# A mixture of experts behind a graph network: the tiles of the last stage with 128 rows in place of 256

## The chip, the core and the metric

The kernel runs on one core of a Trainium2 chip, in one launch. The core has five engines with a queue of their own: TensorE (PE, the matrix array), VectorE (DVE), ScalarE (ACT), GpSimd (POOL) and SyncE (SP, which here only issues transfers). They meet through semaphores: an instruction waits until a counter has reached a number. The metric is the device time of one execution in microseconds; lower is better.

## The reference

There are 16 graphs of 512 nodes with 128 features. A layer norm and a graph network (two convolutions, a distance matrix that weighs messages, a gated update) give a new state for each node. Then each node goes through the two best of eight experts:

```python
xn = (x - mu) * jax.lax.rsqrt(var + EPS) * gamma + beta
logits = jnp.einsum('bsd,de->bse', xn, Wr) + br
top_vals, top_idx = jax.lax.top_k(logits, K)          # K = 2 of E = 8
w = jax.nn.softmax(top_vals, axis=-1)
...
for e in range(E):
    h = jax.nn.gelu(jnp.einsum('bsd,dh->bsh', xn, W1[e]) + b1[e], approximate=False)
    y_e = jnp.einsum('bsh,hd->bsd', h, W2[e]) + b2[e]
    y = y + y_e * w_full[..., e, None]
return x + y
```

Everything is float32; the hidden width is 256.

## The kernel before, in words

The graphs are taken one after the other. The nodes of the first 14 graphs are routed: POOL scatters each node's normalized row, its two weights and its row number into a table `routed` in memory, sorted by expert. A tile is 256 rows of one expert: SP loads its rows (`xt`) and the expert's weights (`w_t`, 392 KB), PE transposes the rows (`turn`, one transpose for each 128 rows), ACT and DVE split them into a high and a low part, PE makes the hidden products (`hidden`, six products for the two halves of the hidden width), ACT applies gelu, PE makes the second product (`second`: a bias product and four products in full float32), DVE weighs the rows (`weigh`), and POOL adds them into `out` with two indirect transfers of 128 rows each.

From the sixth graph on, four tiles run beside each graph: 44 streamed tiles, numbers 0 to 43. They take only full tiles. What is left of the 14 graphs, 3072 rows, runs after the last graph, in the tail of the program: 19 tiles, numbers 44 to 62, which is enough for whatever the eight experts' remainders are; tiles past the last real one work on a region of dummy rows. The last two graphs aren't routed but go through all eight experts: 32 dense items of 256 rows, whose results DVE adds up in SBUF. `last_items` mixes the two kinds: five tiles, then one or two dense items for each tile, and the dense items that remain.

In the tail every engine runs over that list with a lead or a lag. At step i PE transposes the tile of item i + 2, makes the hidden products of item i + 1 and the second product of item i. PE works strictly in this order, so a tile whose rows haven't come holds up everything behind it.

The loads of the tail stand in SP's queue in the order of `loads_in_order`, each tile five tiles ahead. Tiles 44 to 49 wait until the adds of tile n - 6 have landed, so tile 49 waits for the last streamed add; later ones wait until the add of tile n - 6 has begun (`add_begun`). An add waits for its weighed rows and, so that two experts' adds to the same row don't meet, until all adds before the run of its expert have landed. The count for that comes from a table `t_run` that DVE works out beside the last graph, together with each tile's first row and expert (`table_steps`, `LAST` entries). POOL reads it into registers, one `value_load` for each tile, in two halves (`load_starts`, called at lines 1078 and 1083) between the adds of streamed tiles 41, 42 and 43.

Of the kernel before, what the change touches and what calls it, by code (L numbers as in the profile page):

```python
# [7 lines left out]
F32 = mybir.dt.float32  # L8
# [7 lines left out]
P = 128  # L16
# [27 lines left out]
TILES = ROUTED * NODES * TOP // TILE + EXPERTS - 1  # L44
STREAMED = SLOTS * (GRAPHS - FIRST)
LAST = TILES - STREAMED
# [51 lines left out]
C_TRI8 = C_STEP + LAST  # L98
# [36 lines left out]
def constants():  # L135
    c = np.zeros((P, CCOLS), np.float32)
    c[:, C_ID:C_ID + P] = np.eye(P)
    c[:, C_TRI:C_TRI + P] = np.triu(np.ones((P, P)), 1)
    for i in range(SPACE):
        c[[2 * SPACE + i, 3 * SPACE + i], C_DU] = -1.0  # L140
        c[[SPACE + i, 3 * SPACE + i], C_DV] = -1.0
        c[2 * 32 + SPACE + i, C_DU] = -1.0
        c[3 * 32 + SPACE + i, C_DV] = -1.0
    c[:, C_IOTA:C_IOTA + EXPERTS] = np.arange(EXPERTS)
    c[:, C_IOTA + EXPERTS] = EXPERTS
    c[:, C_BASE:C_BASE + EXPERTS] = np.arange(EXPERTS) * REGION
    c[:, C_START:C_START + EXPERTS] = np.arange(EXPERTS) * REGION // P
    c[:, C_TID:C_TID + NT] = np.arange(P)[:, None] + P * np.arange(NT) - NODES
    c[:, C_STEP:C_STEP + LAST] = np.arange(LAST) * TILE
    c[:, C_TRI8:C_TRI8 + 64] = np.tril(np.ones((8, 8))).reshape(-1)  # L150
    c[:, C_OH:C_OH + 64] = np.eye(8).reshape(-1)
    for e in range(EXPERTS):
        c[[e, B2_LO + e], C_SEL + e] = 1.0
    return c


def pad_rows():

    r = np.zeros((LAST * TILE, ROW), np.float32)
    r[:, R_ID] = (TOKENS + np.arange(LAST * TILE)).astype(np.uint32).view(np.float32)  # L160
    return r


def gnn_moe(nc, x, x_t, adj_t, weights, vectors, consts, pads, routed, w_all, out):
# [4 lines left out]
    with ExitStack() as ctx:  # L169
# [9 lines left out]
        with ExitStack() as early:  # L179
            def once(name, shape, dt=F32):  # L180
# [97 lines left out]
        y_last = [tile[:, t, h * TILE:(h + 1) * TILE].rearrange("p (t d) -> p t d", t=TT)  # L278
                  for tile in (adj, ex) for t in range(NT) for h in range(NODES // TILE)]
        y_last += [x_ln[:, t:t + TT, :] for t in range(0, NT, TT)]  # L280
        y_last += [gh[:, 0:TILE].rearrange("p (t d) -> p t d", t=TT)]
        ids = sb("ids", [P, LAST, TT], U32)

# [150 lines left out]
        def _(sp):  # L434
# [22 lines left out]
            def tile_loads(j, at, e):  # L457
                sp.dma_start(xt[j][:], routed[bass.ds(at, TILE), :].rearrange("(t p) c -> p t c", p=P)).then_inc(
                    xt_in[j], 16)
                sp.dma_start(w_t[j][:].bitcast(F32), w_all[bass.ds(e, 1), :, :].rearrange("e p h -> p (e h)")).then_inc(  # L460
                    w_in[j], 16)

            def choice(table, i):
                at = sp.value_load(t_start[table][0:1, i:i + 1], min_val=0, max_val=DUMMY + (LAST - 1) * TILE)
                e = sp.value_load(t_expert[table][0:1, i:i + 1], min_val=0, max_val=EXPERTS - 1)
                return at, e
# [8 lines left out]
            def iteration(g, tail, more, moe):  # L475
# [48 lines left out]
                if d == ROUTED - 1:  # L524

                    sp.wait_ge(tab_step, TAB_STEPS * (ROUTED - 1 - TAB_FIRST) + 2)
                    for e in range(EXPERTS):
                        at = sp.value_load(t_pad[0:1, e:e + 1], min_val=e * REGION, max_val=e * REGION + TOKENS)
                        sp.dma_start(routed[bass.ds(at, TILE), :], pads[0:TILE, :]).then_inc(pads_stored, 16)
# [10 lines left out]
            def last_loads(n):  # L540
                at, e = choice(2, n - STREAMED)
                if n < STREAMED + LANDED:
                    sp.wait_ge(added, 16 * TT * (n - LANDED + 1))
                else:
                    sp.wait_ge(add_begun, n - LANDED - STREAMED + 1)
                if n >= STREAMED + RING:
                    sp.wait_ge(pe_y, number[n - RING] + 1)
                    sp.wait_ge(own_done, n - RING + 1)
                tile_loads(n % RING, at, e)
# [13 lines left out]
            sp.wait_ge(added, 16 * TT * (STREAMED + LAST))  # L563

        @block.tensor
        def _(pe):
# [43 lines left out]

            def turn(n, j, loads, s=0, free=1):
# [6 lines left out]
            def hidden_products(psum, w, x_h, x_l):  # L618
                for h in range(HALVES):
                    half = psum[:, h * TILE:(h + 1) * TILE]  # L620
                    pe.matmul(half, w[:, h * P:(h + 1) * P], x_h, start=True, stop=False)  # L621
                    pe.matmul(half, w[:, h * P:(h + 1) * P], x_l, start=False, stop=False)
                    last = pe.matmul(half, w[:, (2 + h) * P:(3 + h) * P], x_h, start=False, stop=True)  # L623
                last.then_inc(pe_h, 1)

            def hidden(n, j, loads, m=None):
# [5 lines left out]
                hidden_products(HID[bank_set(m)], w_t[j], xT_h[n % 2][:], xT_l[n % 2][:])  # L632

            def dense_hidden(m, q, e, u, k):
# [4 lines left out]
                hidden_products(HID[bank_set(m)], wd[k % DENSE_BUFFERS], xd_h[q][:, cols], xd_l[q][:, cols])  # L639

            def second(m, w):

                rows_of = YO[bank_set(m)][:, 0:TILE]
# [3 lines left out]
                pe.matmul(rows_of, w[:, X_SEL:X_SEL + 1].broadcast_to([P, P]), b2_r[:, :, :].rearrange("p t d -> p (t d)"),  # L647
                          start=True, stop=False)
                for t in range(TT):
                    for h in range(HALVES):  # L650
                        last = pe.matmul(rows_of[:, t * P:(t + 1) * P], ge[m % 2][:, h, t * P:(t + 1) * P],  # L651
                                         w[:, X_W2 + h * P:X_W2 + (h + 1) * P].bitcast(F32), start=False,
                                         stop=(t == TT - 1 and h == HALVES - 1))
# [161 lines left out]
            for i in range(-2, len(items)):  # L815
# [9 lines left out]
                if 0 <= i < len(items):  # L825
                    item = items[i]
                    second(item[0], w_t[item[2]] if is_tile(item) else wd[item[4] % DENSE_BUFFERS])
# [8 lines left out]
        def _(act):  # L836
# [8 lines left out]
            def turned(n, s=0, before=None):  # L845
# [4 lines left out]
                nc.scalar.copy(xT_h[n % 2][:], XT[s][:, 0:TILE]).then_inc(xT_hi, 1)  # L850

            def gelu(m, w):
# [3 lines left out]
                for h in range(HALVES):  # L856
                    last = nc.scalar.activation(ge[m % 2][:, h, :], HID[bank_set(m)][:, h * TILE:(h + 1) * TILE], ACT.Gelu,  # L857
# [135 lines left out]
            for i in range(-2, len(items)):  # L993
# [3 lines left out]
                if i + 1 >= 0 and i + 1 < len(items):  # L997
                    item = items[i + 1]
                    if is_tile(item):
                        act.wait_ge(w_in[item[2]], item[3])  # L1000
                        gelu(item[0], w_t[item[2]])
# [15 lines left out]
        def _(pool):  # L1017
# [13 lines left out]
            def load_starts(a, b):  # L1031

                for i in range(a, b):
                    run_starts.append(pool.value_load(t_run[0:1, i:i + 1], min_val=16 * TT * STREAMED,
                                                      max_val=16 * TT * (STREAMED + LAST)))

            def last_add(n, m):
# [71 lines left out]
        def _(dve):  # L1109
# [163 lines left out]
            def table_steps(d, tiles, table):  # L1273
# [14 lines left out]
                def count():  # L1288
                    step(nc.vector.tensor_scalar(t_c[:], COUNTS[0:1, :], float(TILE - 1) if every else 0.0, None,
                                                 ALU.add), wait=every)  # L1290
                    if every:
                        step(nc.vector.tensor_scalar(t_pad[:], t_c[:], -float(TILE - 1), None, ALU.add), wait=False)

                def tables(beside):
# [5 lines left out]
                    steps = cst[0:1, C_STEP:C_STEP + tiles]  # L1300
                    oh, ends = t_oh[:, 0:tiles, :], t_le[:, 0:tiles, :]
                    step(nc.vector.tensor_scalar(t_q[:], t_c[:], -TILE, None, ALU.bitwise_and), beside=beside)
# [45 lines left out]
            def tile_lo(n, s=0):  # L1348
                dve.wait_ge(xT_hi, n + 1)
                nc.vector.tensor_tensor(xT_l[n % 2][:], XT[s][:, 0:TILE], xT_h[n % 2][:].bitcast(F32),  # L1350
                                        ALU.subtract).then_inc(xT_split, 1)

            def own_weight(n, j, loads):
                dve.wait_ge(w_in[j], loads)
                dve.wait_ge(xt_in[j], loads)
                nc.vector.tensor_tensor(pick_w[n % 4][:], xt[j][:, :, R_W:R_W + EXPERTS],
                                        over(w_t[j][:, X_OH:X_OH + EXPERTS].bitcast(F32), 1, [P, TT, EXPERTS]),
                                        ALU.mult).then_inc(own_step, 1)
                dve.wait_ge(own_step, n + 1)
                nc.vector.tensor_reduce(own_w[n % 4][:], pick_w[n % 4][:], AX.X, ALU.add).then_inc(own_done, 1)  # L1360

            def take_places(n, j, loads):
                dve.wait_ge(xt_in[j], loads)
                nc.vector.tensor_copy(ids[:, n - STREAMED, :], xt[j][:, :, R_ID].bitcast(U32))

            def weigh(n, m=None):
# [4 lines left out]
                nc.vector.tensor_tensor(y, YO[bank_set(m)][:, 0:TILE].rearrange("p (t d) -> p t d", t=TT),  # L1371
                                        over(own_w[n % 4][:], 2, [P, TT, P]), ALU.mult).then_inc(y_done, 1)
# [325 lines left out]
```

## Time and profile before

| what | us |
|---|---|
| median of 3 runs | 607.22 (607.19 to 608.03) |
| the profiled execution | 605.61 |
| span of its profile | 603.8 |
| PE busy | 586.2 (97% of the span) |
| VectorE, ScalarE, POOL busy | 480.4, 368.3, 338.5 |

The span runs from the first instruction to the last; all times of rows are microseconds from its start. PE is busy nearly throughout, and the chain of waits ends on POOL. The tail of the program begins near 496 us, when the last graph's own matmuls are done, and takes about 107 us.

### The profile page before, as it was taken

How to read it: one execution, taken by the hardware profiler on the slowest of the kernel's cores; microseconds unless marked ns; L12 is line 12 of the kernel's file. 1: busy time of each engine (PE TensorE's matmuls, PEld its weight loads, DVE VectorE, ACT ScalarE, POOL GpSimd, SP SyncE). 2: the span in 40 equal slices, each digit the busy share in tenths (PEclk: the TensorE clock that was granted, in tenths of full speed). 3: DMA queues.
4: the chain of work that ended last, by engine and by line, in shares of the span. 5: the costliest groups of instructions: out<-in, count | busy, mean ns of one | idle time of the engine just before them, and what ended most of it. 6: DMA issues, size and time to landing. Idle time of an engine off the chain costs nothing. (4 is left out here: it accounts for less than half of the span.)

```text
span 603.8 us, 12898 instructions
## 1 busy us (share of the span) xinstructions
PE 586.2 (97%) x3936; PEld 516.8 (86%) x3936; DVE 480.4 (80%) x2014; ACT 368.3 (61%) x733; POOL 338.5 (56%) x249
## 2 busy tenths in 40 slices
PE   8999999999999999999999999999999999999995
PEld 6878878787879797979898989889897969999995
DVE  7989889897988888898989798979888875653432
ACT  4664637465758584848485766767575744655542
POOL 2000505233358686777676767868676855555775
PEclk9999999999999999999999999999999998999999
DMA  8524472835466768576565665756667676666854
GB/s 294 203 76 169 156 231 69 314 99 185 113 199 148 222 136 229 129 203 137 176 162 154 154 175 148 185 144 160 155 138 215 178 165 130 155 156 149 230 83 82
DMA packets 85860, 99.72 MB, mean 165 GB/s; under 512 B 7520, under 2 KB 62560, under 8 KB 85472
## 3 DMA queue, kind: packets, MB, share of 16 engines
q1 hardware_dynamic: 64064, 82.37, 43.9%
q0 software_dynamic: 21728, 16.53, 17.1%
q8 instruction: 32, 0.52, 0.4%
q14 instruction: 36, 0.29, 0.1%
HBM read 74.95 MB, written 30.39 MB: 174 GB/s over the span
## 5 line engine op out<-in xcount | busy, mean ns | idle before, releaser
L1024 POOL DMA_INDIRECT out<-y_t,xt x88 | 158.2, 1798 | 85.0 <-DMA out<-y_t,xt 48.2
L1059 POOL DMA_INDIRECT routed<-row,at_u x112 | 118.0, 1054 | 137.8 <-DVE at_u L1268 106.4
L570 PE MATMUL C<-cv_h,w_hi 128*128 128x256 f32 (+1 forms) x432 | 129.1, 299 | 2.6 <-ACT tz L937 1.0
L571 PE MATMUL C<-cv_l,w_hi 128*128 128x256 f32 (+1 forms) x432 | 123.4, 286 | 0.0
L572 PE MATMUL C<-cv_h,w_lo 128*128 128x256 f32 (+1 forms) x432 | 123.3, 285 | 0.0
L570 PEld LDWEIGHTS C<-cv_h,w_hi 128*128 128x128 f32 x432 | 81.7, 189 | 5.5 <-ACT tz L937 2.9
L571 PEld LDWEIGHTS C<-cv_l,w_hi 128*128 128x128 f32 x432 | 81.5, 189 | 0.9
L572 PEld LDWEIGHTS C<-cv_h,w_lo 128*128 128x128 f32 x432 | 81.4, 189 | 0.7
L761 PE MATMUL G<-ex,msg_t 128*128 128x512 f32 x128 | 57.7, 593 | 0.0
L651 PE MATMUL Y<-w_t,ge 128*128 128x128 f32 x424 | 56.0, 275 | 0.0
L651 PEld LDWEIGHTS Y<-w_t,ge 128*128 128x128 f32 x424 | 52.0, 192 | 3.1 <-issue 2.6
L857 ACT ACTIVATE ge<-H,w_t 128x256 f32<-128x256 f32 x106 | 44.4, 470 | 8.6 <-PE H L623 4.8
L1350 DVE TENSOR_TENSOR xT_l<-H,xT_h 128x256 fp32r<-128x256 f32 x53 | 22.2, 418 | 33.5 <-ACT xT_h L850 33.5
L761 PEld LDWEIGHTS G<-ex,msg_t 128*128 128x128 f32 x128 | 23.1, 190 | 23.0 <-issue 23.0
L1483 DVE TENSOR_TENSOR ex<-ex,adj 128x512 f32<-128x512 f32 x64 | 39.8, 679 | 0.0
L570 PE MATMUL G<-xlT_h,w_hi 128*128 128x512 f32 x96 | 38.2, 397 | 0.6 <-DVE xlT_l L1199 0.6
L572 PE MATMUL G<-xlT_h,w_lo 128*128 128x512 f32 x96 | 38.0, 395 | 0.0
L571 PE MATMUL G<-xlT_l,w_hi 128*128 128x512 f32 x96 | 37.8, 394 | 0.0
L969 ACT ACTIVATE tr<-G,dv 128x512 f32<-128x512 f32 x16 | 11.0, 688 | 41.8 <-PE G L572 41.8
L1045 POOL DMA_INDIRECT out<-adj,ids x16 | 24.9, 1555 | 20.7 <-issue 17.7
L621 PE MATMUL H<-xT_h,w_t 128*128 128x256 f32 x106 | 32.2, 303 | 2.2 <-DVE xT_l L1350 2.2
L965 ACT CAST cv_h<-G 128x512 fp32r<-128x512 f32 x16 | 9.4, 586 | 36.4 <-PE G L761 36.4
(273 smaller groups left out, 1627.0 us busy)
## 6 DMA issues: line engine op xcount, KB each, us to landing
w_t<-w_all SPq DMA_DIRECT2D x63, 392.0 KB, 3.7
adj<-adj_t SPq DMA_DIRECT2D x16, 1024.0 KB, 5.8
xt<-routed SPq DMA_DIRECT2D x63, 144.0 KB, 2.7
wd<-w_all SPq DMA_DIRECT2D x11, 392.0 KB, 4.3
x_ln<-x SPq DMA_DIRECT2D x16, 256.0 KB, 2.8
x_res<-x_t SPq DMA_DIRECT2D x16, 256.0 KB, 6.2
out<-x SPq DMA_DIRECT2D x15, 256.0 KB, 3.9
w_all<-w_s SPq DMA_DIRECT2D x1, 3136.0 KB
```

Of the source, the lines that this page charges most:

```text
L570: pe.matmul(psum, hi(w), rhs_h, start=start, stop=False)
L571: pe.matmul(psum, hi(w), rhs_l, start=False, stop=False)
L572: return pe.matmul(psum, lo(w), rhs_h, start=False, stop=stop)
L621: pe.matmul(half, w[:, h * P:(h + 1) * P], x_h, start=True, stop=False)
L651: last = pe.matmul(rows_of[:, t * P:(t + 1) * P], ge[m % 2][:, h, t * P:(t + 1) * P], w[:, X_W2 + h * P:X_W2 + (h + 1) * P].bitcast(F32), ...
L761: last = pe.matmul(G0[:], msg_t[:, j, :], ex[:, j, :], start=(j == 0), stop=(j == NT - 1))
L857: last = nc.scalar.activation(ge[m % 2][:, h, :], HID[bank_set(m)][:, h * TILE:(h + 1) * TILE], ACT.Gelu, bias=w[:, X_B1 + h:X_B1 + h + 1] ...
L1024: nc.gpsimd.indirect_dma_start(out=out, out_offset=bass.IndirectOffsetOnAxis(ap=xt[j][:, t, R_ID:R_ID + 1].bitcast(U32), axis=0), in_=y_t[ ...
L1045: nc.gpsimd.indirect_dma_start(out=out, out_offset=bass.IndirectOffsetOnAxis(ap=ids[:, i, t:t + 1], axis=0), in_=y_last[i][:, t, :], in_of ...
L1059: nc.gpsimd.indirect_dma_start(out=routed, out_offset=bass.IndirectOffsetOnAxis(ap=ats_u[d % 2][:, n:n + 1], axis=0), in_=rows[d % 2][:, n ...
L1350: nc.vector.tensor_tensor(xT_l[n % 2][:], XT[s][:, 0:TILE], xT_h[n % 2][:].bitcast(F32), ALU.subtract).then_inc(xT_split, 1)
L1483: nc.vector.tensor_tensor(ex[:, j, :], ex[:, j, :], adj[:, j, :], ALU.mult).then_inc(a_prod, 1)
```

## The change

The tail's tiles have 128 rows: one transpose, hidden products 128 columns wide, a second product of a bias product and two products, and one indirect add. The number of tiles follows from the rows left: 112 blocks of 128 rows in all, less 88 streamed, plus 7 for remainders, is 31 in place of 19, and there are 31 adds in place of 38. The streamed tiles stay as they are. `last_items` gives one dense item after each tile from the fifth on, in place of one or two. The tables on DVE, the padding rows and the buffers for the results follow the new count.

```diff
-TILES = ROUTED * NODES * TOP // TILE + EXPERTS - 1
 STREAMED = SLOTS * (GRAPHS - FIRST)
-LAST = TILES - STREAMED
+LAST = ROUTED * NODES * TOP // P - TT * STREAMED + EXPERTS - 1
+ADDS = TT * STREAMED + LAST
...
-                    for entry in dense[k:k + 1 + n % 2]:
+                    for entry in dense[k:k + 1]:
...
-            def tile_loads(j, at, e):
-                sp.dma_start(xt[j][:], routed[bass.ds(at, TILE), :].rearrange("(t p) c -> p t c", p=P)).then_inc(
-                    xt_in[j], 16)
+            def tile_loads(j, at, e, blocks=TT):
+                sp.dma_start(xt[j][:, 0:blocks, :], routed[bass.ds(at, blocks * P), :].rearrange(
+                    "(t p) c -> p t c", p=P)).then_inc(xt_in[j], 16)
...
-                row_transposes(XT[s], xt[j], TT).then_inc(pe_xtT, 1)
+                row_transposes(XT[s], xt[j], blocks_of(n)).then_inc(pe_xtT, 1)
...
-                hidden_products(HID[bank_set(m)], w_t[j], xT_h[n % 2][:], xT_l[n % 2][:])
+                rows = blocks_of(n) * P
+                hidden_products(HID[bank_set(m)], w_t[j], xT_h[n % 2][:, 0:rows], xT_l[n % 2][:, 0:rows], rows)
...
-                for t in range(TT):
+                for t in range(blocks):
                     for h in range(HALVES):
                         last = pe.matmul(rows_of[:, t * P:(t + 1) * P], ge[m % 2][:, h, t * P:(t + 1) * P],
...
-                for t in range(TT):
-                    nc.gpsimd.indirect_dma_start(
-                        out=out, out_offset=bass.IndirectOffsetOnAxis(ap=ids[:, i, t:t + 1], axis=0),
-                        in_=y_last[i][:, t, :], in_offset=None, compute_op=ALU.add).then_inc(added, 16)
+                nc.gpsimd.indirect_dma_start(
+                    out=out, out_offset=bass.IndirectOffsetOnAxis(ap=ids[:, i, 0:1], axis=0),
+                    in_=y_last[i][:, 0, :], in_offset=None, compute_op=ALU.add).then_inc(added, 16)
...
-                    steps = cst[0:1, C_STEP:C_STEP + tiles]
+                    steps = cst[0:1, C_STEP_LAST:C_STEP_LAST + LAST] if every else cst[0:1, C_STEP:C_STEP + SLOTS]
```

On PE, around the fifth tile of the tail and the first dense item, the order before is this (`xt` are a tile's rows, `xT` its transposed parts, `xd` a dense graph's, `w_t` and `wd` their weights, `ge` the gelu, H, G and Y banks of PSUM):

```order
L647 MATMUL G<-b_r,w_t 128x256 [waits y_done,gelu_done]
L651 MATMUL G<-w_t,ge 128x128 x4
L621 MATMUL G<-xd_h,wd 128x256 [waits gelu_done,wd_in0,xd_split]
L622 MATMUL G<-xd_l,wd 128x256
L623 MATMUL G<-xd_h,wd 128x256
L621 MATMUL G<-xd_h,wd 128x256
L622 MATMUL G<-xd_l,wd 128x256
L623 MATMUL G<-xd_h,wd 128x256
L647 MATMUL Y<-b_r,w_t 128x256 [waits y_done,gelu_done]
L651 MATMUL Y<-w_t,ge 128x128 x4
L589 MATMUL G<-cst,xt 128x128 [waits xT_split,xt_in1]
L589 MATMUL G<-cst,xt 128x128
```

And the same place on PE in the changed kernel:

```order
L652 MATMUL G<-b_r,w_t 128x128 [waits y_done,gelu_done]
L656 MATMUL G<-w_t,ge 128x128 x2
L590 MATMUL H<-cst,xt 128x128 [waits xT_split,xt_in1]
L625 MATMUL G<-xd_h,wd 128x256 [waits gelu_done,wd_in0,xd_split]
L626 MATMUL G<-xd_l,wd 128x256
L627 MATMUL G<-xd_h,wd 128x256
L625 MATMUL G<-xd_h,wd 128x256
L626 MATMUL G<-xd_l,wd 128x256
L627 MATMUL G<-xd_h,wd 128x256
L652 MATMUL Y<-b_r,w_t 128x128 [waits y_done,gelu_done]
L656 MATMUL Y<-w_t,ge 128x128 x2
L625 MATMUL H<-xT_h,w_t 128x128 [waits gelu_done,w_in1,xT_split]
```

The transpose of tile 49 (it waits for `xt_in1`) has moved from behind the first dense item's hidden products and the fifth tile's second product to ahead of both, and is one instruction in place of two.

On POOL, at the end of its queue, the last of the register loads of `t_run`, the two adds of streamed tile 43 and the adds of the tail stand like this before:

```order
L1034 TENSOR_LOAD t_run
L1034 ISA x2
L1024 DMA out<-y_t,xt 13056x128 [waits added,y_done]
L1024 DMA out<-y_t,xt 13056x128
L1045 DMA out<-adj,ids 13056x128 [waits y_done,added,pads_stored,out_set0,out_set1]
L1045 DMA out<-adj,ids 13056x128
L1045 DMA out<-adj,ids 13056x128 [waits y_done,added]
L1045 DMA out<-adj,ids 13056x128
```

In the changed kernel, on POOL at the same place:

```order
L1043 TENSOR_LOAD t_run
L1043 ISA x2
L1033 DMA out<-y_t,xt 12160x128 [waits added,y_done]
L1033 DMA out<-y_t,xt 12160x128
L1053 DMA out<-adj,ids 12160x128 [waits y_done,added,pads_stored,out_set0,out_set1]
L1053 DMA out<-adj,ids 12160x128 [waits y_done,added] x15
L1053 DMA out<-ex,ids 12160x128 [waits y_done,added] x15
```

Each tile of the tail has one add in place of two, and each add now has a wait of its own. The register loads ahead of these rows are 9 before the adds of tile 42 and 10 before those of tile 43; they become 15 and 16.

## Rows read from the trace of the kernel before

**Rows 1.** The page's chain that ended last, by line.
```profile
POOL out L1045 3%; POOLq L169 0%; POOLq L1043 0%
```

**Rows 2.** Timelines of PE, POOL and SP's queue: start, duration, instruction; the last ones.
```profile
595.97 1.05 PE L651 MATMUL Y<-wd,ge 128*128 128x128 f32 x8
597.03 1.55 POOL L1045 DMA_INDIRECT out<-gh,ids  x1 [0.30 <-issue]
597.77 0.39 SPq L560 DMA_DIRECT2D out<-x  x1
```

**Rows 3.** A window in the middle of the tail: busy time of each engine, granted clock.
```profile
core 0: us, PE busy (x) PEld busy (x) DVE busy (x) ACT busy (x) POOL busy (x), PEclk, DMA share, GB/s
540.00:550.00 10.00, 9.56 (x84) 9.28 (x82) 3.99 (x16) 5.22 (x13) 5.08 (x4) 1.00 0.56 136
```

**Rows 4.** Timeline of PE, bias products of three items in a row.
```profile
558.66 0.28 PE L647 MATMUL G<-b_r,w_t 128*128 128x256 f32 x1
...
560.59 0.28 PE L647 MATMUL Y<-b_r,wd 128*128 128x256 f32 x1
...
562.28 0.28 PE L647 MATMUL G<-b_r,wd 128*128 128x256 f32 x1
```

**Rows 5.** Timeline of PE, inside one step: hidden products, bias product, next hidden product.
```profile
535.19 0.28 PE L622 MATMUL H<-xd_l,wd 128*128 128x256 f32 x1
...
535.78 0.28 PE L647 MATMUL G<-b_r,w_t 128*128 128x256 f32 x1
...
536.70 0.36 PE L621 MATMUL G<-xT_h,w_t 128*128 128x256 f32 x1
```

**Rows 6.** Timeline of PE, the router's product with 32 columns and the next product.
```profile
459.60 0.26 PE L772 MATMUL C<-pre,ones_r 128*128 128x32 f32 x1
459.71 0.49 PE L570 MATMUL G<-cv_h,w_hi 128*128 128x512 f32 x1
```

**Rows 7.** The line of the register loads on POOL's queue: all, one window, the next.
```profile
L1034 POOLq TENSOR_LOAD <-t_run x19: 282/291/508, 489.4 to 500.6; - x19
...
L1034 POOLq TENSOR_LOAD <-t_run x1: 297/297/297, 494.1 to 494.1; - x1
...
L1034 POOLq TENSOR_LOAD <-t_run x1: 291/291/291, 495.7 to 495.7; - x1
```

**Rows 8.** Timeline of POOL, the adds of tiles 42, 43 and 44.
```profile
495.43 1.55 POOL L1024 DMA_INDIRECT out<-y_t,xt  x1 [2.75 <-DVE y_t L1371]
...
502.19 1.55 POOL L1024 DMA_INDIRECT out<-y_t,xt  x1 [3.19 <-issue]
...
508.30 1.56 POOL L1045 DMA_INDIRECT out<-adj,ids  x1 [2.69 <-DVE adj L1371]
510.16 1.55 POOL L1045 DMA_INDIRECT out<-adj,ids  x1 [0.30 <-issue]
```

**Rows 9.** SP's queue, loads of tiles 49 and 50; time from issue to landing.
```profile
507.56 0.39 SPq L458 DMA_DIRECT2D xt<-routed  x1
...
509.78 0.39 SPq L458 DMA_DIRECT2D xt<-routed  x1
...
DMA to landing us min/median/max: 2.2/3.1/3.8
```

**Rows 10.** Timeline of PE, first tile, first dense item, transpose of tile 49.
```profile
499.08 0.40 PE L621 MATMUL H<-xT_h,w_t 128*128 128x256 f32 x1 [2.21 <-DVE xT_l L1350]
...
509.81 0.37 PE L621 MATMUL G<-xd_h,wd 128*128 128x256 f32 x1
...
511.60 0.38 PE L589 MATMUL G<-cst,xt 128*128 128x128 f32 x2
```

**Rows 11.** Windows at the head of the tail, columns as in Rows 3.
```profile
501.00:503.00 2.00, 2.00 (x12) 2.00 (x12) 0.81 (x4) 1.40 (x5) 0.81 (x1) 0.57 0.56 114
503.00:505.00 2.00, 2.00 (x20) 2.00 (x20) 0.76 (x5) 0.99 (x4) 1.69 (x2) 1.00 0.82 201
```

**Rows 12.** Timeline of DVE, one of the table's longer instructions.
```profile
477.80 0.33 DVE L1318 TENSOR_TENSOR t_of<-t_oh,t_f 1x171 f32<-1x171 f32 x1
```

**Rows 13.** Timeline of PE, its longest wait in the tail.
```profile
529.43 0.36 PE L621 MATMUL G<-xd_h,wd 128*128 128x256 f32 x1 [0.84 <-issue]
```

More of the change, by code:

```diff
@@ L97 @@
 C_STEP = C_TID + NT
-C_TRI8 = C_STEP + LAST
+C_STEP_LAST = C_STEP + SLOTS
+C_TRI8 = C_STEP_LAST + LAST
 C_OH = C_TRI8 + EXPERTS * EXPERTS
@@ L274, in gnn_moe @@
         ats_u = [sb(f"at_u{i}", [P, NT * 2], U32) for i in range(2)]
[L278 to L282, printed above, removed]
+        y_last = [tile[:, t, h * P:(h + 1) * P].unsqueeze(1)
+                  for tile in (adj, ex) for t in range(NT) for h in range(NODES // P)]
+        ids = sb("ids", [P, LAST, 1], U32)
         t_c = sb("t_c", [1, EXPERTS], I32)
@@ L463, in choice @@
             def choice(table, i):
-                at = sp.value_load(t_start[table][0:1, i:i + 1], min_val=0, max_val=DUMMY + (LAST - 1) * TILE)
+                at = sp.value_load(t_start[table][0:1, i:i + 1], min_val=0, max_val=DUMMY + (TAKEN - TILE if table < 2 else (LAST - 1) * P))
                 e = sp.value_load(t_expert[table][0:1, i:i + 1], min_val=0, max_val=EXPERTS - 1)
@@ L562, in _ @@
                 sp.wait_ge(out_set[i], 16 * GRAPHS // 2)
-            sp.wait_ge(added, 16 * TT * (STREAMED + LAST))
+            sp.wait_ge(added, 16 * ADDS)
         @block.tensor
@@ L615, in turn, with hidden_products @@
                     pe.wait_ge(xT_split, n + 1 - free)
-                row_transposes(XT[s], xt[j], TT).then_inc(pe_xtT, 1)
-            def hidden_products(psum, w, x_h, x_l):
+                row_transposes(XT[s], xt[j], blocks_of(n)).then_inc(pe_xtT, 1)
+            def hidden_products(psum, w, x_h, x_l, rows):
                 for h in range(HALVES):
-                    half = psum[:, h * TILE:(h + 1) * TILE]
+                    half = psum[:, h * TILE:h * TILE + rows]
                     pe.matmul(half, w[:, h * P:(h + 1) * P], x_h, start=True, stop=False)
@@ L638, in dense_hidden, with second @@
                 cols = slice(u * TILE, (u + 1) * TILE)
-                hidden_products(HID[bank_set(m)], wd[k % DENSE_BUFFERS], xd_h[q][:, cols], xd_l[q][:, cols])
-            def second(m, w):
-                rows_of = YO[bank_set(m)][:, 0:TILE]
+                hidden_products(HID[bank_set(m)], wd[k % DENSE_BUFFERS], xd_h[q][:, cols], xd_l[q][:, cols], TILE)
+            def second(m, w, blocks=TT):
+                rows_of = YO[bank_set(m)][:, 0:blocks * P]
                 pe.wait_ge(gelu_done, m + 1)
@@ L646, in second @@
                     pe.wait_ge(y_done, m if m <= STREAMED else m - 1)
-                pe.matmul(rows_of, w[:, X_SEL:X_SEL + 1].broadcast_to([P, P]), b2_r[:, :, :].rearrange("p t d -> p (t d)"),
+                pe.matmul(rows_of, w[:, X_SEL:X_SEL + 1].broadcast_to([P, P]), b2_r[:, 0:blocks, :].rearrange("p t d -> p (t d)"),
                           start=True, stop=False)
-                for t in range(TT):
+                for t in range(blocks):
                     for h in range(HALVES):
@@ L652, in second @@
                                          w[:, X_W2 + h * P:X_W2 + (h + 1) * P].bitcast(F32), start=False,
-                                         stop=(t == TT - 1 and h == HALVES - 1))
+                                         stop=(t == blocks - 1 and h == HALVES - 1))
                 last.then_inc(pe_y, 1)
@@ L826, in _ @@
                     item = items[i]
-                    second(item[0], w_t[item[2]] if is_tile(item) else wd[item[4] % DENSE_BUFFERS])
+                    if is_tile(item):
+                        second(item[0], w_t[item[2]], 1)
+                    else:
+                        second(item[0], wd[item[4] % DENSE_BUFFERS])
                 if i == AT_SUM:
@@ L849, in turned, with gelu @@
                     act.wait_ge(pe_h, n - 1 if before is None else before + 1)
-                nc.scalar.copy(xT_h[n % 2][:], XT[s][:, 0:TILE]).then_inc(xT_hi, 1)
-            def gelu(m, w):
+                rows = TILE if n < STREAMED else P
+                nc.scalar.copy(xT_h[n % 2][:, 0:rows], XT[s][:, 0:rows]).then_inc(xT_hi, 1)
+            def gelu(m, w, rows=TILE):
                 act.wait_ge(pe_h, m + 1)
@@ L856, in gelu @@
                 for h in range(HALVES):
-                    last = nc.scalar.activation(ge[m % 2][:, h, :], HID[bank_set(m)][:, h * TILE:(h + 1) * TILE], ACT.Gelu,
+                    last = nc.scalar.activation(ge[m % 2][:, h, 0:rows], HID[bank_set(m)][:, h * TILE:h * TILE + rows], ACT.Gelu,
                                                 bias=w[:, X_B1 + h:X_B1 + h + 1].bitcast(F32))
@@ L1000, in _ @@
                         act.wait_ge(w_in[item[2]], item[3])
-                        gelu(item[0], w_t[item[2]])
+                        gelu(item[0], w_t[item[2]], P)
                     else:
@@ L1288, in count @@
                 def count():
-                    step(nc.vector.tensor_scalar(t_c[:], COUNTS[0:1, :], float(TILE - 1) if every else 0.0, None,
+                    step(nc.vector.tensor_scalar(t_c[:], COUNTS[0:1, :], float(P - 1) if every else 0.0, None,
                                                  ALU.add), wait=every)
                     if every:
-                        step(nc.vector.tensor_scalar(t_pad[:], t_c[:], -float(TILE - 1), None, ALU.add), wait=False)
+                        step(nc.vector.tensor_scalar(t_pad[:], t_c[:], -float(P - 1), None, ALU.add), wait=False)
                 def tables(beside):
@@ L1349, in tile_lo @@
                 dve.wait_ge(xT_hi, n + 1)
-                nc.vector.tensor_tensor(xT_l[n % 2][:], XT[s][:, 0:TILE], xT_h[n % 2][:].bitcast(F32),
+                rows = TILE if n < STREAMED else P
+                nc.vector.tensor_tensor(xT_l[n % 2][:, 0:rows], XT[s][:, 0:rows], xT_h[n % 2][:, 0:rows].bitcast(F32),
                                         ALU.subtract).then_inc(xT_split, 1)
@@ L1691 @@
     args = [nc.dram_tensor(n, t.shape, F32, kind="ExternalInput").ap() for n, t in arrays.items()]
-    routed = nc.dram_tensor("routed", (DUMMY + LAST * TILE, ROW), F32, kind="Internal").ap()
+    routed = nc.dram_tensor("routed", (DUMMY + LAST * P, ROW), F32, kind="Internal").ap()
     w_all = nc.dram_tensor("w_all", (EXPERTS, P, XCOLS), F32, kind="Internal").ap()
-    out = nc.dram_tensor("out", (TOKENS + LAST * TILE, P), F32, kind="ExternalOutput").ap()
+    out = nc.dram_tensor("out", (TOKENS + LAST * P, P), F32, kind="ExternalOutput").ap()
     gnn_moe(nc, *args, routed, w_all, out)
```

31 lines of the change are left out of this document (18 added, 13 removed).

## The prediction

> **What bounds the kernel now.** Read the chain of waits on the page first. It ends on POOL, in the adds into `out` [rows 1], so at first sight the end is POOL's. Then look at the last instruction of each engine [rows 2]: the last eight matmuls start at 595.97 and end at 597.02, the last add starts at 597.03, the last store of a dense graph is issued at 597.77. Two chains reach the end together, and shortening one leaves the other. Next comes the window in the middle of the tail [rows 3]: of 10 us PE is busy for 9.56 and POOL for 5.08. The steps show the same: PE goes from one item's bias product to the next in 1.93 us where the step holds a tile's two transposes and in 1.69 where it doesn't [rows 4]. From the first dense item at 509.81 [rows 10] to 597.02 are 87.2 us. It holds 14 tile steps and 32 dense steps, the second half of the fifth tile (0.92: the bias product and eight instructions, 535.78 to 536.70 [rows 5]) and four row transposes (0.4): 14 x 1.93 + 32 x 1.70 + 1.3 = 82.7. So PE waits only 4.5 us of the tail; the largest piece is at 529.43 (0.84 by its row, 1.1 by the step's length), in the router of the last graph [rows 13]. PE is the bound of the tail, with POOL just behind it.
>
> At the head of the tail stands another chain, which decides when PE may begin: streamed tile 43 is added (502.19), both adds land, only then is the load of tile 49 issued (507.56), it lands 3.1 later, and PE transposes it at 511.60 [rows 8 to 10]. PE was 0.9 us from waiting there.
>
> **Work on PE.** A 128-row tile drops one transpose ((1.93 - 1.70) / 2 = 0.11) and two of four full-precision products (half of 0.80, which is 0.92 less the bias product: 0.40). It keeps its six hidden products and the bias product, at 128 columns in place of 256. No product of that kind with 128 columns is in the trace. At 256 columns such a product takes 0.118 (five from 535.19 to 535.78) [rows 5]; at 32 columns the next one still starts 0.11 later [rows 6], because each brings its own weight load. So I take 0.11 for 128: 7 x 0.008 = 0.05 saved. The tile step becomes 1.93 - 0.11 - 0.40 - 0.05 = 1.37. Bounds: 0.20, the price of a full-precision 128-column product (0.80 / 4) above, and 0.06, half of the 256-column price, below; the 32-column row is the nearest kind and the value I use.
>
> Half the rows thus cost 71% of the time. In the order, the five first tiles stay, then 26 tiles and 32 dense items follow: 26 x 1.37 + 32 x 1.70 + 0.5 (second half of the fifth tile, now shorter) + 0.4 = 90.9, against 82.7: **+8.2 us**. The seven blocks of rows that go do not pay for the weight loads of 12 more tiles on PE.
>
> The Trainium skill (TensorE: Matmul & The Clock Gate, section Back-to-back issue gap) gives about 81 ns for each pair of weight load and matmul at 128 columns. The 32-column pairs here took 110 ns, so the trace does not agree; by the page's figure the sum would be 26 x 7 x 0.03 = 5.5 us lower, some 616.5.
>
> **When PE may begin.** POOL reads one run start per tile into a register (`load_starts`), 19 of them before and 31 now. They stand in POOL's own queue: the first half between the adds of tiles 41 and 42, the rest between tiles 42 and 43. In the trace nine go from 489.4 to 494.1 and ten from 495.7 to 500.6 [rows 7], that is 4.9 / 9 = 0.545 each; adds 42 and 43 start at 495.43 and 502.19, 1.3 to 1.6 after the last register load began [rows 8]. They are on the path: 9 become 15 and 10 become 16. Add 42 moves by 6 x 0.545 = 3.3, add 43 by **6.5 us**. Behind add 43 wait: the load of tile 49 (it wants all streamed adds landed), the first tile's add, and through it the loads of tiles 50 on. Bounds: at least 0, if the time were only the cover of other waits (the gap before add 43 is 3.19, and gaps of POOL without register loads behind them reach 2.69 in [rows 8]); at most 12 x 0.59 = 7.1 (first batch, 4.7 / 8).
>
> The Trainium skill (DMA: Bandwidth & Descriptors, section Latency and other measured facts) puts the floor of such a load into a register at about 600 ns. By it the 12 cost 7.2 us, and the sum would be 0.7 higher. It speaks against the change as the rows do, which have 545 ns.
>
> The table itself grows on VectorE from 19 to 31 entries: seven instructions over some 171 elements, 0.33 each [rows 12], get 63% more of them. At most that is 7 x 0.21 = 1.5, at least nothing; I take half, 0.7. The weighing of tile 40 waits behind it, and with it its add; POOL's earlier work covers some of it, so I put +0.4 on POOL's chain.
>
> So tile 49's load goes out at 507.56 + 6.5 + 0.4 = 514.5 and is there at 517.6. PE is ready for it before: by itself it needs less than before for five smaller tiles, and tile 48's load, behind add 42, moves by half as much. The transpose of tile 49 now stands ahead of the first dense item's hidden products, one step earlier than before, so nothing covers the wait. PE stands where it stood at 509.81 only at 517.6: **+7.8 us**. After PE's wait of 2.21 us before 499.08 its granted clock was 0.57 up to 503, so mostly the 1.2 GHz level, and then 1.00, the 2.4 GHz level [rows 10, 11]. I expect the same after this longer wait; 4 us at half clock lose half of them: **+2.1**, with 0 as the other end.
>
> **What goes.** POOL has 31 adds for 38: 7 x 1.86 (508.30 to 510.16) = 13.0 us less, and its chain of 31 x 1.86 and about eight waits for landed adds at the starts of experts (2.7 each) is 79 us, under PE's 91. So the loads that wait for an add to begin come in time, and of PE's 4.5 us of waits only the router's 1.1 stays: **-3.4**. Tightest is tile 50: 509.78 + 6.9 + 3.1 = 519.8, wanted one pair of steps after 517.6, at 520.7; a landing of 3.8 is still in time. ScalarE and VectorE have shorter instructions per tile and stay under PE. Weight traffic grows by 12 x 392 KB in the tail, spread over 90 us, behind a lead of five tiles; I cost it at nothing, at up to 2 us if landing slows. Between a dense item's hidden products and its second half PE now has a tile's short half only, which is less cover for ScalarE's gelu; I cost it at nothing too, and allow up to 2 us.
>
> **Sum.** 8.2 + 7.8 + 2.1 - 3.4 = +14.7. The path from the last matmul to the end (603.8 - 597.02 = 6.8) now ends on the store and stays. The profiled execution, 605.61, would become 620.3; the median of the runs, 1.6 above it, 607.22 + 14.7 = 622.
>
> **Rivals.**
> - 128-column products cost as full-precision ones do, 0.20: 26 x 7 x 0.09 = 16.4 more, 638. For it: nothing between 32 and 256 columns is in the trace, and the weight load hides up to 0.1 us of a small product. Against it: the 32-column product shows no excess. 0.15.
> - POOL's register loads are covered (other gaps of POOL are as long): the 6.5 goes, and with a shorter wait part of the 2.1: about +7.2, 614.5. Against it: both adds start 1.3 to 1.6 after the last load. 0.10.
> - Faster: the products cost by their columns, 0.06, so a tile step is 1.02, and the register loads are covered too. Then 26 x 0.35 = 9.1 less on PE and 8.6 less at the head: 14.7 - 17.7 = -3.0, 604. It turns at a tile step of 1.13 us. Against it is the pace of 0.11 at 32 columns. 0.04. In between, about the old time, 0.03.
> - That the tail is POOL's, as the chain of waits says, would give 13 us back; but PE's waits are 4.5 us in all, and the sum already returns 3.4 of them.
>
> **Chances.** The forecast 0.68, its own range 614 to 629 (6.5 by its bounds nearest to it, gelu and landing up to 2 each, clock 0 to 2). With most of the second case below and much of the first above, the range is 611 to 640. A measurement of this kernel can tell 0.2% (1.2 us) from no change. Slower by more: 0.68 + 0.15 + 0.10 = 0.93; within: 0.03; faster: 0.04.
>
> **What would show it.** The 31 register loads at about 0.55 each, adds 42 and 43 near 499 and 509; tile 49's load near 514.5; PE idle for some 5 us before its transpose and at a low clock behind it; tile steps of 1.37 and pairs of 3.07; the 128-column products 0.11 apart; the chain of waits ending on PE and the last store, POOL done several us earlier. I am wrong if PE meets tile 49 without a wait, if these products run at 0.06 or 0.20, or if POOL still adds at the end.

## The result, and the profile after

The changed kernel takes 620.69 us (median of 10 runs, 619.21 to 625.59), the kernel before on the same chip 606.97 (10 runs, 604.80 to 608.03): a ratio of 1.0238, 95% interval 1.0211 to 1.0265, so 2.4% slower, 13.7 us. The forecast was 622, in a range from 611 to 640. The profiled execution of the changed kernel took 621.86, with a span of 619.2.

The lines of the changed code stand a little further down: the adds at 1024 are now at 1033, those at 1045 at 1053, the register loads at 1043, the products at 625 to 627, 652 and 656.

First the chain that ended last, by engine and by line (before: [rows 1]).

```profile
PE 15%; DMA 11%; POOL 10%; issue 6%; DVE 2%; POOLq 1%; ACT 0%; SPq 0%; DVEq 0%; ACTq 0%
DMA out<-y_t,xt 10%; POOL out L1033 7%; PE G L656 4%; PE Y L656 3%; POOL routed L1067 2%; POOLq L1043 1%; PE G L625 1%; PE G L626 1%; PE G L627 1%; PE H L627 1%; PE H L626 1%; PE G L652 1%; PE H L625 1%; DMA w_t<-w_all 1%; PE H L590 1%
```

It no longer ends on POOL. It runs back through PE's products to the adds of the streamed tiles and, between these, to the register loads. The last instructions of POOL, PE and SP's queue (before: [rows 2]):

```profile
607.01 1.55 POOL L1053 DMA_INDIRECT out<-ex,ids  x1 [0.30 <-issue]
...
614.51 1.05 PE L656 MATMUL Y<-wd,ge 128*128 128x128 f32 x8
...
616.30 0.39 SPq L561 DMA_DIRECT2D out<-x  x1
```

POOL is done 7 us before PE, and the store of a dense graph is last. The head of the tail, on POOL and its queue (before: [rows 7, 8]):

```profile
L1043 POOLq TENSOR_LOAD <-t_run x31: 282/284/503, 491.8 to 509.8; - x31
...
491.56 1.57 POOL L1033 DMA_INDIRECT out<-y_t,xt  x1 [4.19 <-DMA out<-y_t,xt]
...
501.05 1.55 POOL L1033 DMA_INDIRECT out<-y_t,xt  x1 [6.06 <-issue]
...
511.10 1.55 POOL L1033 DMA_INDIRECT out<-y_t,xt  x1 [6.64 <-DVE adj L1382]
...
517.09 1.55 POOL L1053 DMA_INDIRECT out<-adj,ids  x1 [2.58 <-DMA out<-y_t,xt]
```

The adds of tiles 42 and 43 stood 2.75 and 3.19 us behind the instruction ahead of them before; now it is 6.06 and 6.64, with 15 and 16 register loads in the gaps. The last of these begins at 509.8, 1.3 before the add. The releaser in brackets of the second gap names VectorE, but the gap is full of POOL's own loads.

What waits for them, on SP's queue and on PE (before: [rows 9, 10]), and the windows behind that wait (before: [rows 11]):

```profile
516.35 0.34 SPq L459 DMA_DIRECT2D xt<-routed  x1
...
518.32 0.48 PE L590 MATMUL H<-cst,xt 128*128 128x128 f32 x1 [3.88 <-DMA xt<-routed]
```

```profile
515.00:517.00 2.00, 0.00 (x0) 0.00 (x0) 0.11 (x1) 0.00 (x0) 0.00 (x0) 0.97 0.38 33
517.00:519.00 2.00, 0.68 (x3) 0.68 (x4) 0.00 (x0) 0.17 (x1) 1.61 (x2) 0.50 0.61 136
519.00:521.00 2.00, 2.00 (x12) 2.00 (x11) 1.19 (x8) 0.94 (x3) 1.70 (x2) 0.50 0.97 195
521.00:523.00 2.00, 2.00 (x11) 2.00 (x11) 1.58 (x11) 0.60 (x3) 1.36 (x1) 0.50 1.12 288
523.00:525.00 2.00, 2.00 (x17) 2.00 (x16) 0.43 (x3) 0.31 (x3) 0.00 (x0) 0.82 0.96 235
```

PE stands idle for 3.88 us, and behind that the granted clock is 0.50, the 1.2 GHz level, for some 5.6 us. Then a pair of a tile and a dense item in the steady part, on PE (before: [rows 4, 5]):

```profile
551.80 0.22 PE L652 MATMUL Y<-b_r,w_t 128*128 128x128 f32 x1
551.86 0.66 PE L656 MATMUL Y<-w_t,ge 128*128 128x128 f32 x4
552.28 0.31 PE L625 MATMUL H<-xT_h,w_t 128*128 128x128 f32 x1
552.42 0.28 PE L626 MATMUL H<-xT_l,w_t 128*128 128x128 f32 x1
552.53 0.27 PE L627 MATMUL H<-xT_h,w_t 128*128 128x128 f32 x1
552.64 0.28 PE L625 MATMUL H<-xT_h,w_t 128*128 128x128 f32 x1
552.76 0.27 PE L626 MATMUL H<-xT_l,w_t 128*128 128x128 f32 x1
552.87 0.28 PE L627 MATMUL H<-xT_h,w_t 128*128 128x128 f32 x1
552.98 0.35 PE L652 MATMUL G<-b_r,wd 128*128 128x256 f32 x1
...
554.05 0.27 PE L590 MATMUL H<-cst,xt 128*128 128x128 f32 x1
...
554.88 0.22 PE L652 MATMUL Y<-b_r,w_t 128*128 128x128 f32 x1
```

The pair takes 554.88 - 551.80 = 3.08, and products of 128 columns start 0.11 apart.

### The profile page after: what moved, and what is told of

The parts are those of the page before. It is cut to its first block and busy times, and to the rows that moved or that the text cites. A ratio compares the mean times of both kernels' runs of the same rounds, so it can differ in the third digit from the quotient of the medians.

```text
span 619.2 us, 13374 instructions
## 1 busy us (share of the span) xinstructions
PE 596.8 (96%) x3985; PEld 527.4 (85%) x3985; DVE 481.3 (78%) x2074; ACT 372.3 (60%) x769; POOL 331.0 (53%) x242
## 5 line engine op out<-in xcount | busy, mean ns | idle before, releaser
L1033 POOL DMA_INDIRECT out<-y_t,xt x88 | 161.8, 1839 | 90.5 <-DMA out<-y_t,xt 47.1
L1067 POOL DMA_INDIRECT routed<-row,at_u x112 | 117.9, 1053 | 137.8 <-DVE at_u L1276 105.4
L1359 DVE TENSOR_TENSOR xT_l<-H,xT_h 128x256 fp32r<-128x256 f32 (+1 forms) x73 | 26.7, 366 | 72.4 <-ACT xT_h L859 72.4
L656 PE MATMUL Y<-w_t,ge 128*128 128x128 f32 x468 | 66.9, 282 | 0.0
L866 ACT ACTIVATE ge<-H,w_t 128x256 f32<-128x256 f32 (+1 forms) x146 | 54.9, 427 | 16.3 <-PE H L627 12.6
L656 PEld LDWEIGHTS Y<-w_t,ge 128*128 128x128 f32 x468 | 59.5, 195 | 3.1 <-issue 2.6
L625 PE MATMUL H<-xT_h,w_t 128*128 128x256 f32 (+1 forms) x146 | 44.2, 303 | 2.9 <-DVE xT_l L1359 2.3
L627 PE MATMUL H<-xT_h,w_t 128*128 128x256 f32 (+1 forms) x146 | 41.5, 285 | 0.0
L626 PE MATMUL H<-xT_l,w_t 128*128 128x256 f32 (+1 forms) x146 | 41.5, 284 | 0.0
```

Source lines behind the costliest of these rows:

```text
L866: last = nc.scalar.activation(ge[m % 2][:, h, 0:rows], HID[bank_set(m)][:, h * TILE:h * TILE + rows], ACT.Gelu, bias=w[:, X_B1 + h:X_B1 + ...
L1033: nc.gpsimd.indirect_dma_start(out=out, out_offset=bass.IndirectOffsetOnAxis(ap=xt[j][:, t, R_ID:R_ID + 1].bitcast(U32), axis=0), in_=y_t[ ...
L1067: nc.gpsimd.indirect_dma_start(out=routed, out_offset=bass.IndirectOffsetOnAxis(ap=ats_u[d % 2][:, n:n + 1], axis=0), in_=rows[d % 2][:, n ...
```

## The experiments

Ratios are against the kernel before, run on the same chip. The first question was the 6.5 us of register loads: are they on the path?

**1. Run starts read one by one in the changed kernel.** Its 31 register loads no longer stand in two batches; each is read just ahead of its own add.

```diff
-                    load_starts(0, LAST // 2)
-                if d == ROUTED:
-                    load_starts(LAST // 2, LAST)
+                start = run_start(i)
                 pool.wait_ge(y_done, m + 1)
-                pool.wait_ge(added, run_starts[i])
+                pool.wait_ge(added, start)
```

> The changed kernel, but each run start is read into its register just ahead of its own add, not in two batches ahead of the adds of tiles 42 and 43. Head theory (the register loads hold up POOL): add 42 near 497, add 43 near 503 in place of 511, tile 49's load some 7 us earlier, PE transposes tile 49 near 511 to 512; time 612 to 614. Rival (the loads were covered, all the loss is PE's dearer tiles): add 43 stays near 510, time 619 to 621.

Measured: 611.00 (610.78 to 612.52), ratio 1.0068 (1.0051 to 1.0085). POOL and PE at the head:

```profile
501.82 1.55 POOL L1033 DMA_INDIRECT out<-y_t,xt  x1 [2.49 <-DMA out<-y_t,xt]
...
507.98 1.55 POOL L1049 DMA_INDIRECT out<-adj,ids  x1 [2.75 <-issue]
...
513.57 0.33 PE L590 MATMUL H<-cst,xt 128*128 128x128 f32 x1 [0.49 <-DMA xt<-routed]
```

The first add of the tail is 9.1 us earlier than in the changed kernel, and the time falls by 9.7, a little more than expected. Not all of the 9.1 is the register loads: from add 41 to the first add of the tail it is 18.75 us here (from 489.23) and 25.53 in the changed kernel (from 491.56), which is 6.8 less; the other 2.3 stand ahead of the loads, for add 41 itself begins earlier. So of the loss of 13.7 the register loads and what waits behind them are between 6.6 (run 2, where they come alone) and 9.7.

**2. The kernel before with 12 more register loads**, six in each batch, into registers that nobody reads.

```diff
+                for i in range(a, a + 6):
+                    pool.value_load(t_run[0:1, i:i + 1], ...
```

> The kernel before with 12 more register loads whose values are not used, 6 in each batch, as many as the change adds. Head theory: add 42 3.3 us later, add 43 6.5 later, and with POOL's whole chain of adds the end: 611 to 615 against 607. Rival (covered): 606 to 608.

Measured: 613.56 (612.68 to 614.03), ratio 1.0109 (1.0092 to 1.0126). The gaps are those of the changed kernel, with no other part of the change in place:

```profile
500.60 1.55 POOL L1024 DMA_INDIRECT out<-y_t,xt  x1 [6.09 <-issue]
...
510.67 1.55 POOL L1024 DMA_INDIRECT out<-y_t,xt  x1 [6.66 <-DVE adj L1374]
```

12 loads cost 613.56 - 606.92 = 6.64 us of time, 0.55 each. The Trainium skill (DMA: Bandwidth & Descriptors, section Latency and other measured facts) has about 600 ns as the floor; the rows and the time here are a little under it.

**3. Run starts read one by one in the kernel before** (the same edit as in 1).

> The kernel before with each run start read just ahead of its add. Head theory: add 42 waits for its weighed rows at 495 anyway and add 43 for add 42's landing, so 19 loads cost the head under 1 us: 605.5 to 607.5. If a register load in front of each add delays POOL's chain by its 0.55 us instead (19 x 0.55 = 10): 612 or more.

Measured: 605.88 (605.48 to 607.62), ratio 0.9984 (0.9974 to 0.9993). The 19 loads cost the kernel before 1.0 us, next to nothing: without them adds 42 and 43 still stand 2.41 and 2.47 us behind the add ahead (2.75 and 3.19 before). It is the one version that is faster than the kernel before.

**4. Hidden products of the 128-row tiles at 256 columns again**, half of them stale, to price the columns.

```diff
-                hidden_products(HID[bank_set(m)], w_t[j], xT_h[n % 2][:, 0:rows], xT_l[n % 2][:, 0:rows], rows)
+                hidden_products(HID[bank_set(m)], w_t[j], xT_h[n % 2][:], xT_l[n % 2][:], TILE)
```

> The changed kernel with the hidden products of the 128-row tiles 256 columns wide again (the upper half multiplies old columns and is not read). Weight-load theory (a product costs 0.11 at any width up to here): 26 x 6 x 0.007 = 1.1 us more, 621 to 622.5. Rival (a product costs by its columns): 26 x 6 x 0.05 = 8 us more, 628 to 630.

Measured: 619.90 (617.69 to 621.96), ratio 1.0204 (1.0183 to 1.0224). Products of the low part and behind it:

```profile
561.96 0.28 PE L626 MATMUL H<-xT_l,w_t 128*128 128x256 f32 x1
562.08 0.28 PE L627 MATMUL H<-xT_h,w_t 128*128 128x256 f32 x1
```

At twice the columns they are 0.12 apart in place of 0.11, and the time has not risen (621 to 622.5 was expected). The columns cost next to nothing here.

**5 and 11. Work in PE's wait.** 14 products into an unused bank ahead of the transpose of tile 49; run twice, the second time beside the changed kernel itself (run 12).

```diff
+                if i == FILL_AT:
+                    pe.wait_ge(x1_ready, g + 1)
+                    for _ in range(FILL):
+                        pe.matmul(M[:], ones_r[:], xc_h[:], start=True, stop=True)
```

> The changed kernel with 14 products of 512 columns into an unused bank on TensorE ahead of the transpose of tile 49, where it otherwise stands idle from 514.4 to 518.3. Clock theory: the half clock behind that wait (518.3 to 523.9) comes from the wait and loses 2.8 us; with the engine kept at work the granted clock is near 1.00 from 519 on and the median falls by 2 to 3 us, 617.7 to 618.7. Rival: the time is given back later (the loads of the next tiles are late anyway), 620 to 621, although the clock is full there. If the products take more than the wait (3.9 us), the time rises instead.

> The kernel with 14 products in the wait ahead of tile 49 again, beside the changed kernel on the same chip. Clock theory: its median is 2 to 3 us under that of the changed kernel. Rival: within 1 us of it, as in the first run.

> The changed kernel itself, as the measure for the three beside it: 620 to 621.5.

Measured: 621.00 (618.69 to 625.00), ratio 1.0245 (1.0211 to 1.0280); then 622.14 (619.85 to 622.95), ratio 1.0247 (1.0226 to 1.0268), beside 620.84 (620.63 to 626.65), ratio 1.0248 (1.0217 to 1.0279). Windows of the second of these, to be held against those of the changed kernel above:

```profile
519.00:521.00 2.00, 1.30 (x13) 1.14 (x11) 0.73 (x7) 0.84 (x2) 1.70 (x2) 1.00 0.91 191
521.00:523.00 2.00, 2.00 (x18) 1.83 (x18) 1.73 (x12) 0.89 (x3) 1.10 (x1) 1.00 0.97 219
```

The clock is full, at the 2.4 GHz level, and the medians do not fall. The clock theory is half right: the wait does cost the clock, but what it takes is given back later. PE is quicker through its next steps and meets the tiles' loads earlier. In run 11's profile it is 1.7 us ahead of the changed kernel's after the last graph's work (540.93 for the tile step that begins at 542.60 there), waits 0.70 us for a tile's weights (520.29) and 0.56 for a tile's rows (591.73), and ends its last product at 615.46, where the changed kernel has 615.56. In run 5's profile the two longest of these waits are 0.36 and 0.29, and 2.2 us are still left at the last product (613.32); that is the fastest of its four runs, and the runs of each of the two spread over 3 to 6 us, so a gain under 1 us can't be excluded.

**6. The order alone**: the kernel before with one dense item behind each tile of 256 rows (`dense[k:k + 1]`).

> The kernel before, with one dense item behind each tile in place of alternately one and two (the order part of the change alone, tiles of 256 rows kept). POOL theory: a tile of 256 rows costs POOL two adds of 1.86 and about 1 us of waits, 4.7 in all, and PE only 3.63 with one dense item, so the loads that wait for adds hold PE back while the 14 tiles last: 611 to 615. Rival: the order costs nothing, 606 to 608.

Measured: 614.65 (613.14 to 615.58), ratio 1.0110 (1.0093 to 1.0128). PE waits for loads that wait for POOL, five times between 537 and 569 (1.40, 2.13, 2.06, 0.71 and 2.21 us); the third of them:

```profile
549.42 0.55 PE L589 MATMUL H<-cst,xt 128*128 128x128 f32 x2 [2.06 <-DMA xt<-routed]
```

As expected: with two adds per tile this order makes POOL the bound of the first part of the tail.

**7. Two products less per tile.** The changed kernel without the product of the low part in either half of a 128-row tile; that part of the sum is left out.

```diff
-                    pe.matmul(half, w[:, h * P:(h + 1) * P], x_l, start=False, stop=False)
+                    if low:
+                        pe.matmul(half, w[:, h * P:(h + 1) * P], x_l, start=False, stop=False)
```

> The changed kernel without the two hidden products of the low part in each tile of 128 rows (that part of the sum is left out). PE theory: from tile 49 on PE is the bound and each product takes 0.11, so 26 x 2 x 0.11 = 5.7 us go and the median is 614.5 to 616. Rival: POOL's adds or the loads pace the tail, 620 to 621.5.

Measured: 620.47 (619.89 to 620.87), ratio 1.0211 (1.0194 to 1.0228). No change: my theory, that PE alone paces the tail, fell. One pair shows why:

```profile
551.27 0.28 PE L629 MATMUL G<-xd_h,wd 128*128 128x256 f32 x1
...
551.64 0.84 ACT L868 ACTIVATE ge<-G,wd 128x256 f32<-128x256 f32 x2 [0.49 <-PE G L629]
...
552.23 0.28 PE L629 MATMUL H<-xT_h,w_t 128*128 128x128 f32 x1
...
552.53 0.19 PEld L654 LDWEIGHTS G<-b_r,wd 128*128 128x128 f32 x1 [0.17 <-ACT ge L868]
552.53 0.38 PE L654 MATMUL G<-b_r,wd 128*128 128x256 f32 x1
```

PE is through with the tile's products sooner, and then the dense item's second half waits for its gelu, which ends at 551.64 + 0.84 = 552.48. The pair stays at 3.07. Two limits of the same length lay on top of each other.

**9 and 10. The gelu halved**, alone and together with 7: of each dense item only the first half of its hidden row goes through the gelu, the rest is left stale.

```diff
-                        gelu(item[0], wd[item[4] % DENSE_BUFFERS])
+                        gelu(item[0], wd[item[4] % DENSE_BUFFERS], TILE, 1)
```

> The changed kernel with only the first half of the gelu of each dense item (the second half of its hidden row is left stale). In the run before, two products less per tile left the pair of items at 3.07 us, because a dense item's second product then began right behind its gelu. Theory: with all products in place PE's own work, 1.37 + 1.70, sets the 3.07, and the gelu only just fits: nothing changes, 620 to 621.5. Rival: the gelu sets the pace, and with 0.4 us less of it per pair the time falls by several us, 612 to 617.

> The changed kernel without the two hidden products of the low part in each 128-row tile and with only the first half of a dense item's gelu (both left out of the sum). Theory: PE's products and the gelu between a dense item's two halves are equal limits of a pair, 3.07 each; with both shortened the pair is 2.85 and 26 x 0.22 = 5.7 us go: 614.5 to 616. Rival: a third limit (POOL's adds, the loads) keeps the time, 619.5 to 621.5.

Measured: 619.80 (618.68 to 620.54), ratio 1.0215 (1.0197 to 1.0234), and 619.12 (616.74 to 620.06), ratio 1.0205 (1.0187 to 1.0223), beside 620.84 of run 12. The first is 1.0 below, a little under what I had put down for no change and far from the rival's 612 to 617. The second was expected at 614.5 to 616, and its rival, a third limit, is nearer. In its profile PE begins a dense item's second half here:

```profile
548.67 0.47 ACT L868 ACTIVATE ge<-G,wd 128x256 f32<-128x256 f32 x1 [0.49 <-PE G L629]
...
548.78 0.61 DVE L1397 SCALAR_TENSOR_TENSOR x<-G,w_d,x 128x128 f32<-128x128 f32 x2
...
549.50 0.19 PEld L654 LDWEIGHTS G<-b_r,wd 128*128 128x128 f32 x1
```

The gelu is over at 549.14, and VectorE's weighing of the dense item before, which frees the bank, at 548.78 + 0.61 = 549.39; the weights go in 0.11 later. Pairs are about 3.00 in place of 3.07, and 26 x 0.07 = 1.8 is about what the time shows (1.7). Behind the gelu stands VectorE, and behind both the adds (below).

**8. Dense items alternately two and one**, as before the change, in the kernel of run 1.

> The changed kernel with each run start read just ahead of its own add (611.0 in the run before) and with dense items alternately two and one behind a tile, as in the kernel before. Theory: PE's work is the same, but the dense items run out some five tiles before the end; these come 1.37 apart on PE and 1.86 and waits for landed adds on POOL, so the end is POOL's again: 613 to 617. Rival: the order makes no difference, 610.5 to 611.5.

Measured: 618.74 (618.01 to 619.82), ratio 1.0189 (1.0172 to 1.0206), 7.7 above run 1. The direction was expected, the size is above what I gave. POOL's last add is issued at 609.38, when SP's last store has been out since 596.06. With 128-row tiles one dense item to a tile is the better order.

## Why the prediction was right, and where it was not

**The register loads: right, and shown.** Adds 42 and 43 are 9.49 and 10.05 apart from the add before, where it was 6.25 and 6.76 in the profile before: 3.2 + 3.3, the 6.5 of the sum. Runs 1 and 2 put it in and take it out. The rest of this term was two misses that partly cancel: add 41 came 2.4 late, not 0.4, and tile 49's load landed in 2.0 us, not 3.1. PE stood at the transpose at 518.3; the forecast was 517.6. The 0.4 was put down to the longer table on VectorE, and the 2.4 are not that: with the table of 19 entries add 41 begins at 491.08 in run 2 and 491.82 in run 3, with that of 31 entries at 489.23 in run 1. What moves it stays open.

**The products: right.** 0.11 for a product of 128 columns, 3.07 for a pair. The rivals at 0.20 and 0.06 per product fall with run 4 and the rows. The trace does not agree with the 81 ns of the Trainium skill (TensorE: Matmul & The Clock Gate, section Back-to-back issue gap) at 128 columns either: it has 110.

**The half clock: real, but not seen in the time.** Its rows are there (5.6 us, so some 2.8 us of work lost, forecast 2.1), and runs 5 and 11 remove it without a gain in the medians. As a cost in time this term of the sum failed.

**POOL's adds: the step that failed.** The prediction had "31 x 1.86 and about eight waits for landed adds at the starts of experts (2.7 each) is 79 us, under PE's 91", and from that a return of 3.4 us of waits. The eight pauses are there, and in each the rows had been weighed at least 3.1 us before the add; but they sum to 36.6 us where they were 22.4 before: 4.6 each in place of 2.8. From the first add of the tail to the end of the last, POOL took 91.5 us (517.09 to 608.56) for 31 adds; before it was 90.3 (508.30 to 598.58) for 38. Seven adds less (13.0 us) were paid back in full by pauses (14.2 us more). One of them, before and after, ended by the row that comes last:

```profile
530.48 1.55 POOL L1045 DMA_INDIRECT out<-adj,ids  x1 [0.30 <-issue]
534.61 1.55 POOL L1045 DMA_INDIRECT out<-adj,ids  x1 [2.57 <-issue]
```

```profile
526.01 0.28 DVE L1382 TENSOR_TENSOR adj<-Y,own_w 128x128 f32<-128x128 f32 x1
...
527.99 1.55 POOL L1053 DMA_INDIRECT out<-adj,ids  x1 [0.30 <-issue]
534.99 1.55 POOL L1053 DMA_INDIRECT out<-adj,ids  x1 [5.44 <-DVE adj L1382]
```

In the second the releaser names VectorE, but its weighing for that add was over at 526.29; the add waits for the landing of the one at 527.99. What the DMA engines did in one microsecond of each pause (queue, packets, MB, share of the 16 engines), before from 532 to 533, after from 530.5 to 531.5:

```profile
q0 software_dynamic: 67, 0.03, 46.2%
```

```profile
q1 hardware_dynamic: 102, 0.23, 83.2%
q0 software_dynamic: 9, 0.00, 2.9%
```

Before, the adds' own queue has the engines to itself there. After, the loads issued by SP hold 83% of them in this microsecond and 50% over the whole pause. The other traces fit: the pauses for landed adds with under 1% for SP's queue are 2.42 to 2.69 us long (the kernel before and run 6), those with 30% or more are 3.77 to 6.24 (the changed kernel and run 1), with one of 2.90 in run 1 against it; run 8's last pause, with no load under way, is 2.53. That the loads are the cause is read from the traces; no run tested it alone. Nor is it known which of two things brings them there. The load of a later tile goes out when an add begins: with two adds per tile it has 1.86 us of lead on the add that the next expert waits for, with one the load and that add start together. And there are more loads: from the first add of the tail to the end of the last, SP issues 26 tiles' weights in place of 14, and its queue takes 58% of the engines in place of 41%. The prediction costed this traffic at nothing, and up to 2 us if landing slows.

So from tile 49 on four things keep nearly one pace: PE's products, a dense item's gelu, VectorE's weighing, and POOL's adds, whose pauses hold back the loads. The prediction costed the gelu's shorter cover at nothing; the room was 0.1 us at most. PE's waits came back: pairs above 3.07 have an excess of about 3.1 us in all where I left 1.1. But only 1.0 of it can be traced to POOL's pauses: at 577.63 PE waits for a tile's weights, whose load went out at 572.64, beside the add at 572.68 and its pause of 4.30 (VectorE waits for the same weights until 577.56):

```profile
572.64 0.33 SPq L461 DMA_DIRECT2D w_t<-w_all  x1
572.68 1.55 POOL L1053 DMA_INDIRECT out<-ex,ids  x1 [4.30 <-DMA out<-adj,ids]
...
577.56 0.17 DVE L1366 TENSOR_TENSOR pick_w<-xt,w_t 128x8 f32<-128x8 f32 x1 [1.02 <-DMA w_t<-w_all]
...
577.63 0.30 PE L625 MATMUL H<-xT_h,w_t 128*128 128x128 f32 x1 [0.51 <-issue]
```

The other 2.1 stand ahead of 542.60, beside the last graph's router on VectorE, where the prediction had the 1.1. So the pauses took back what the seven adds had saved on POOL, and reached the end of this execution with about 1 us.

**The end: wrong, and it helped.** I kept 6.8 us from the last matmul to the end. That was the last add's landing; the store alone takes 619.2 - 615.6 = 3.6. This 3.2 offset the 3.1 us that PE took longer than forecast from the transpose of tile 49 to its last product (97.2 for 94.1). The profiled execution also lay above its runs' median, not below as the one before did, so a sum made for a profile (620.3 for 621.86) and one made for the median (622 for 620.69) miss by 1.6 and 1.3 on opposite sides. The total is better than its terms, and in part that is luck: of 13.7, run 1 gives back 9.7 at the head (forecast 7.8 + 2.1 = 9.9, though the 2.1 of the clock did not count and add 41 brought 2.3 that no term had), and leaves 4.1 for the dearer tiles (8.2 - 3.4 = 4.8).

## What to carry to other kernels

Count what grows with the number of items, not with the rows: here a register load of 0.55 us and a set of weight loads per tile, neither of which shrinks with the tile. Read such a value beside its use, not in a batch ahead of the add that everything waits for. When a tail is cut in smaller pieces, look for the other chains of the same length before pricing a gain, and take the wait for a landed write from a moment with the traffic that there will be.

## What the runs showed of the hardware that was not expected

- A bias product of 128 columns is followed by the next product 0.06 later (551.80 to 551.86), though hidden products of 128 columns are 0.11 apart.
- The pause for landed adds of 128 rows took from 2.4 to 3.5 us before the change and from 3.7 to 5.4 after it, the longer ones in the main with more of SP's loads on the DMA engines.
- A register load costs POOL's queue 0.55 us, of which the load itself is 0.28 and the two instructions behind it 0.15 and 0.02; the trace shows nothing in the rest.
